# Which engine splits the row maxima of attention scores: GpSimd, or VectorE right behind the eighth maximum

## The chip, the cores and the metric

One core of a Trainium2 chip runs the whole program in one launch. The metric is the device time of one execution in microseconds (us). The engines are TensorE (PE in the rows; its weight loads are PEld), VectorE (DVE), ScalarE (ACT), GpSimd (POOL) and SyncE (SP, which here issues DMAs). Each runs its own instruction list in order and waits for the others by semaphores.

## The reference

A transformer block over 4 sequences of 512 tokens with 256 features: layer norm, then attention with 16 heads of 16 features, and beside it a mixture of 8 experts with one expert per token and room for 320 tokens each; both are added to the input.

```python
xn = _layernorm(x, axis=-1)
x = x + _L0_attn_ref(xn, Wqkv_w, Wqkv_b, out_w, out_b) + _L0_ffn_ref(xn, gate_weight, wi, wo)

# attention
qkv = hidden_states @ Wqkv_w.T + Wqkv_b                      # q, k, v: (b, s, 16 heads, 16)
scores = jnp.einsum('bthd,bshd->bhts', q, k) * softmax_scale
attn = jax.nn.softmax(scores, axis=-1)
ctx = jnp.einsum('bhts,bshd->bthd', attn, v).reshape(b, s, d)
return ctx @ out_w.T + out_b

# experts
gate_logits = tokens @ gate_weight.T                         # top-1 routing, first C tokens of each expert
h = jax.nn.gelu(jnp.einsum('ech,ehi->eci', dispatch_data, wi), approximate=False)
expert_out = jnp.einsum('eci,eih->ech', h, wo)
ans = jnp.einsum('tec,ech->th', combine_weights, expert_out)
```

All arrays are float32.

## The kernel before, in words

Products that need float32's precision are made from high and low parts: a value is rounded to a shorter format (the high part, `fp32r` in the rows), the rest is the low part, and TensorE sums products of parts. `hidden` of an expert is split like this by VectorE (L972), the experts' weights by ScalarE (high) and VectorE or GpSimd (low, L897 and L445).

The program has three stages. Up to about 122 us it normalises tokens, projects them and routes them to experts; then the experts run one after the other, up to about 215 us, with the maxima of attention groups 0 and 1 worked in between; then comes attention. This last stage is a loop over 16 groups `g`, each of 4 heads of one sequence (4 groups a sequence, 2 groups a "pair" that shares a block of projected columns). In iteration `g`, TensorE issues in a hand-written order:

- `scores(g, 0..7)`: eight steps of two matmuls (L1285), whose results ScalarE turns into probabilities (L756);
- `max_scores(g + 2, 0..7)`: the eight score blocks of the group after next, with tokens on the other axis (L1180). VectorE takes the negated maximum of each row (`reduce_max`, L946) into `negm`, 128x16 for a group;
- `weigh`: probabilities times values (L1301), and behind it turns (transposes, L1037) and the output projection (L1321).

Scores and maxima share a ring of three slots in PSUM. A step takes a slot only when the step three places ahead of it has been read out, by ScalarE (`s_exp`) or by VectorE (`s_red`). In that ring the first maximum (c0) of an iteration stands three places ahead of the iteration's third scores.

The maxima reach the scores as two extra rows of the stationary operand. For this, `split_max(g)` splits the 128x16 `negm` into a high and a low part, `mpart` (L503 a copy that rounds, L505 a subtraction). TensorE turns `mpart` (`turn_max`, L1037), ScalarE copies the result out of PSUM (L692), and SyncE sends it by DMA into `stack` (L397), where the scores of the next iteration need it. `turn_max(g + 1)` stands in iteration `g` between the third scores and the second half of a `weigh`; all that TensorE has behind it waits with it.

GpSimd's program in the attention stage, for each `g`, in order:

```python
copy_v(g + 1)                # values of the next group, waits for TensorE's weigh (s_pv)   L515
load_stack(p + 3)            # g = 2, 4, 6, 8: 12 DMA issues                               L475
gather(p), combine(p - 1)    # odd g: 4 indirect DMAs; multiply L550 and add L553, a batch
accumulate(...)              # adds a projected half to acc, waits for ScalarE's prj        L563
split_max(g + 2)             # waits for the eighth maximum (s_red)
add_bias(...)                # g = 0, 2, 9, 10                                             L494
```

with `load_stack(3)` and `combine(0)` in `g = 1`. `gather(0)` stands ahead of the loop and waits until the last expert's rows are in DRAM. `split_max(0)` and `split_max(1)` stand between GpSimd's work for the experts. On VectorE, an iteration is eight `reduce_max`, with `normalise(g - 1)` (L993, L998) behind the fifth.

Of the kernel before, what the change touches and what calls it, by code (L numbers as in the profile page):

```python
# [17 lines left out]
F32 = mybir.dt.float32  # L18
# [3 lines left out]
ALU = mybir.AluOpType  # L22
# [19 lines left out]
def transformer_block(nc, x_in, wqkv_in, bqkv_in, wo_in, bo_in, gate_in, wi_in, wout_in, out):  # L42
# [22 lines left out]
    GROUPS = B * H // HG  # L65
# [18 lines left out]
    with ctx:  # L84
# [64 lines left out]
        negm, at = place("negm", [P, 2, HG * TB], F32, at)  # L149
# [91 lines left out]
        s_wy, s_comb = sem("s_wy"), sem("s_comb")  # L241
# [172 lines left out]
        def _(pool):  # L414
# [75 lines left out]
            def add_bias(b):  # L490

                pool.wait_ge(s_bias, 1)
                tiles = slice(b * TB, (b + 1) * TB)
                pool.tensor_tensor(acc[:, tiles, :], acc[:, tiles, :], bias[:, :].unsqueeze(1).to_broadcast([P, TB, D]),  # L494
                                   ALU.add).then_inc(s_xb, 1)

            def split_max(g):

                u = g % 2
                pool.wait_ge(s_red, 8 * g + 8)  # L500
                if g > 1:
                    pool.wait_ge(s_mT, g - 1)
                pool.tensor_copy(mpart[:, u, 0, :], negm[:, u, :]).then_inc(s_mhi, 1)  # L503
                pool.wait_ge(s_mhi, g + 1)
                pool.tensor_tensor(mpart[:, u, 1, :], negm[:, u, :], mpart[:, u, 0, :].bitcast(F32), ALU.subtract  # L505
                                   ).then_inc(s_msplit, 1)

            def copy_v(g):

# [13 lines left out]
            for e in range(1, E - 1):  # L523
                expert(e)
                if e == 1:
                    load_stack(0, (1,))
                    load_ones(0)
                if e in (3, 4):
                    load_stack(1, (e - 3,))
                if e == 2:  # L530
                    pool.memset(vslot[:, :, :, :, HD:HD + 1], 1.0).then_inc(s_vz, 1)
                if e == 5:
                    pool.wait_ge(s_vz, 2)
                    copy_v(0)
                    split_max(0)
            copy_v(1)
            expert(E - 1)

# [7 lines left out]
            def combine(b):  # L546

                tiles = slice(b * TB, (b + 1) * TB)
                pool.wait_ge(d_gather[b], 16 * TB)
                pool.tensor_tensor(y_tok[:, tiles, :], y_tok[:, tiles, :],  # L550
                                   weight[:, tiles].unsqueeze(2).to_broadcast([P, TB, D]), ALU.mult).then_inc(s_wy, 1)
                pool.wait_ge(s_wy, b + 1)
                pool.tensor_tensor(acc[:, tiles, :], acc[:, tiles, :], y_tok[:, tiles, :], ALU.add).then_inc(s_comb, 1)  # L553
# [9 lines left out]
                pool.tensor_tensor(tiles, prj[:, half, :].rearrange("p (i d) -> p i d", i=2), tiles, ALU.add  # L563
                                   ).then_inc(s_acc, 1)

            split_max(1)
            wait_used(pool, 3, E - 1)
            for n in range(4, RING):
                pool.wait_ge(d_parts[n], 16)
# [5 lines left out]
            for g in range(GROUPS):  # L575
# [16 lines left out]
                    accumulate(p - 1, 0)  # L592
                if u == 0 and p >= 2:
                    accumulate(p - 2, 1)
                if g + 2 < GROUPS:
                    split_max(g + 2)
                if g in (0, 2, 9, 10):
                    add_bias((0, 2, 9, 10).index(g))
            accumulate(PAIRS - 2, 1)
# [188 lines left out]
        def _(dve):  # L788
# [151 lines left out]
            def reduce_max(g, c):  # L940

                dve.wait_ge(s_smax, 8 * g + c + 1)
                if c == 0 and g > 1:
# [2 lines left out]
                dve.tensor_reduce(negm[:, g % 2, c:HG * TB:8], ps[:, slot:slot + 2, :], AX_X, ALU.max,  # L946
                                  negate=True).then_inc(s_red, 1)

            def weights_of_tokens():

                chain(route, s_route, dve.tensor_scalar(keep[:], c_b[:], float(CAP), None, ALU.is_lt))
# [14 lines left out]
            def expert(e):  # L966
# [12 lines left out]
                    split_low(1, e + 1)  # L979
                for n in range(FIRST_OF[e], FIRST_OF[e + 1]):  # L980
                    reduce_max(*divmod(n, 8))


            for e in range(E):
# [16 lines left out]
            for g in range(GROUPS):  # L1001
                for c in range(8):
                    if g + 2 < GROUPS:
                        reduce_max(g + 2, c)
                    if g == 0 and c == 0:
                        rows_back(E - 1)
                    if g > 0 and c == 4:
                        normalise(g - 1)
            for half in range(2):
                t = slice(2 * half, 2 * half + 2)  # L1010
                dve.wait_ge(s_last_pt, half + 1)
# [419 lines left out]
```

## Time and profile before

| | |
|---|---|
| device time, median of 3 runs | 421.56 us (419.79 to 426.81) |
| the profiled execution's own time | 424.32 us |
| its span, first to last instruction | 422.4 us |
| mean granted clock of TensorE, share of full speed | 0.96 |
| busy: TensorE matmul | 379.5 us (90%) |
| busy: VectorE | 267.9 us (63%) |
| busy: ScalarE | 259.1 us (61%) |
| busy: GpSimd | 188.1 us (45%) |

Durations and starts come from the one profiled execution, the median from the runs. Busy shares are means over stages in which different engines are the limit; single stretches tell more. A row of the timeline gives start and duration in us, the engine, the line and operation, what it writes and reads, how many instructions were merged, and in brackets how long the engine had been idle and what ended that.

### The profile page before, as it was taken

Reading aid. Unit: us, or ns where it says so; the run is one execution under the profiler, and the core shown is the slowest. Engines: PE = TensorE matmul, PEld = TensorE weight load, DVE = VectorE, ACT = ScalarE, POOL = GpSimd, SP = SyncE. Lnnn points to the kernel's source line nnn. Section 1 sums busy time; section 2 is a strip of 40 time slices with the busy share of each in tenths; the row PEclk is TensorE's granted clock in tenths of the full one; section 3 lists DMA queues with packets and bytes.
Section 4 is the critical chain, followed back from the end, with each engine's and each line's share of the span. In section 5 each row is a group of like instructions: output and inputs, shape, how many; then the busy total and the mean of one; then the engine's idle time right before and its main releaser. Section 6 shows DMA issues by size and latency. Waiting matters only on the chain.

```text
span 422.4 us, 6634 instructions
## 1 busy us (share of the span) xinstructions
PE 379.5 (90%) x2517; PEld 249.4 (59%) x2517; DVE 267.9 (63%) x355; ACT 259.1 (61%) x348; POOL 188.1 (45%) x262
## 2 busy tenths in 40 slices
PE   5998971899999999999988889998999999998893
PEld 4977750899989898899953234343443434443332
DVE  4875750246375675855577958887888898885002
ACT  1467440358547374554747747778777777788760
POOL 2206636034822526232266976558688434111110
PEclk9799995699999999999999989999999999999988
DMA  6784799347873757622144762241925001000101
GB/s 213 234 314 176 264 347 394 108 135 203 228 237 102 224 151 205 212 62 90 34 107 131 152 135 56 75 104 39 197 57 135 19 3 51 3 1 3 51 2 50
DMA packets 35946, 56.01 MB, mean 133 GB/s; under 512 B 4350, under 2 KB 22796, under 8 KB 35916
## 3 DMA queue, kind: packets, MB, share of 16 engines
q1 hardware_dynamic: 27344, 34.22, 24.7%
q0 software_dynamic: 7344, 20.20, 19.0%
q10 hardware_dynamic: 1228, 1.19, 0.8%
q8 instruction: 20, 0.33, 0.3%
q14 instruction: 10, 0.08, 0.1%
HBM read 37.37 MB, written 17.83 MB: 131 GB/s over the span
## 4 chain that ended last, share of the span: by engine, by line
PE 62%; POOL 10%; DVE 8%; DMA 6%; ACT 6%; issue 5%; ACTq 0%; SPq 0%; POOLq 0%; DVEq 0%
PE ps L1301 10%; PE ps L1042 10%; PE ps L1044 9%; PE ps L1043 9%; PE ps L1037 8%; PE ps L1180 7%; PE ps L1285 5%; PE ps L1321 3%; ACT probs L756 3%; POOL xn L542 3%; DVE negm L946 3%; DVE wi_l L897 2%; POOL slots_scratch L455 2%; DMA xd_even<-slots_scratch 2%; DMA slots_scratch<-xn,to_slot 2%
## 5 line engine op out<-in xcount | busy, mean ns | idle before, releaser
L946 DVE TENSOR_REDUCE negm<-ps 128x2 f32<-128x1024 f32 x128 | 153.4, 1223 | 45.5 <-PE ps L1180 44.4
L756 ACT ACTIVATE probs<-ps 128x1024 f32<-128x1024 f32 x128 | 126.9, 1022 | 43.7 <-PE ps L1285 41.7
L445 POOL TENSOR_TENSOR wo_l<-raw_wo,wo_h 128x1024 fp32r<-128x1024 f32 x16 | 38.3, 2401 | 85.8 <-ACT wo_h L638 85.8
L1301 PE MATMUL ps<-probs,vslot 128*32 128x512 f32 (+1 forms) x640 | 72.8, 528 | 2.9 <-ACT poT L737 2.5
L1180 PE MATMUL ps<-stack 48*128 48x512 f32 x256 | 60.6, 468 | 2.6 <-DVE negm L946 1.0
L972 DVE TENSOR_TENSOR hidden<-g,hidden 128x640 fp32r<-128x640 f32 x32 | 31.9, 998 | 43.9 <-ACT hidden L707 43.9
L1285 PE MATMUL ps<-stack 50*128 50x512 f32 x256 | 53.8, 439 | 3.3 <-DVE negm L946 3.3
L475 POOL DMA_DIRECT2D stack<-parts_scratch x96 | 49.0, 524 | 2.5 <-PE ps L1044 1.3
L1180 PEld LDWEIGHTS ps<-stack 48*128 48x128 f32 x256 | 24.3, 186 | 38.8 <-DVE negm L946 14.6
L1042 PE MATMUL ps<-xdT_h,wi_h 128*128 128x320 f32 x128 | 42.0, 328 | 1.7 <-DVE xdT_l L902 1.7
L1042 PE MATMUL ps<-hidden,wo_h 128*128 128x320 f32 x128 | 41.5, 324 | 0.0
L1285 PEld LDWEIGHTS ps<-stack 50*128 50x128 f32 x256 | 24.2, 188 | 29.3 <-issue 14.3
L1044 PE MATMUL ps<-xdT_l,wi_h 128*128 128x320 f32 x128 | 40.7, 318 | 0.0
L1043 PE MATMUL ps<-xdT_h,wi_l 128*128 128x320 f32 x128 | 40.7, 318 | 0.0
L563 POOL TENSOR_TENSOR acc<-prj,acc 128x512 f32<-128x512 f32 x14 | 17.9, 1278 | 48.8 <-ACT prj L747 48.8
L1044 PE MATMUL ps<-hidden,wo_h 128*128 128x320 f32 x128 | 39.5, 309 | 0.0
L1043 PE MATMUL ps<-hidden,wo_l 128*128 128x320 f32 x128 | 39.5, 309 | 0.0
L701 ACT ACTIVATE g<-ps 128x640 f32<-128x640 f32 x32 | 22.6, 706 | 25.2 <-PE ps L1044 25.2
L1301 PEld LDWEIGHTS ps<-probs,vslot 128*32 128x32 f32 x640 | 13.0, 108 | 24.9 <-issue 19.4
L1042 PEld LDWEIGHTS ps<-xdT_h,wi_h 128*128 128x128 f32 x128 | 25.1, 196 | 3.1 <-issue 3.1
L455 POOL DMA_INDIRECT slots_scratch<-xn,to_slot x16 | 16.7, 1047 | 22.2 <-DVE to_slot L893 18.0
L1042 PEld LDWEIGHTS ps<-hidden,wo_h 128*128 128x128 f32 x128 | 24.0, 187 | 3.2 <-issue 2.7
(149 smaller groups left out, 604.3 us busy)
## 6 DMA issues: line engine op xcount, KB each, us to landing
stack<-parts_scratch POOLq DMA_DIRECT2D x96, 128.0 KB, 3.7
raw_wi<-in_L_ffn_wi SPq DMA_DIRECT2D x16, 512.0 KB, 4.5
raw_wo<-in_L_ffn_wo SPq DMA_DIRECT2D x16, 512.0 KB, 5.5
parts_scratch<-parts SPq DMA_DIRECT2D x16, 512.0 KB, 6.1
slots_scratch<-zeros POOLq DMA_DIRECT2D x1, 2560.0 KB, 16.3
acc<-in_L_attn_hidden_states SPq DMA_DIRECT2D x4, 512.0 KB, 5.0
expert_rows_scratch<-y_rows SPq DMA_DIRECT2D x8, 256.0 KB, 2.1
out<-acc SPq DMA_DIRECT2D x3, 512.0 KB, 2.9
```

Of the source, the lines that this page charges most:

```text
L445: pool.tensor_tensor(piece(k, wi_l, wo_l), piece(k, raw_wi, raw_wo), piece(k, wi_h, wo_h).bitcast(F32), ALU.subtract).then_inc(w_lo[k], 1)
L475: pool.dma_start(dst.bitcast(F32), src[half]).then_inc(d_stack[p % 4], 16)
L756: act.activation(probs[:, st, HP * pr:HP * pr + HP, :], ps[:, 2 * slot:2 * slot + 2, :], ACT.Exp, scale=SCALE).then_inc(s_exp, 1)
L946: dve.tensor_reduce(negm[:, g % 2, c:HG * TB:8], ps[:, slot:slot + 2, :], AX_X, ALU.max, negate=True).then_inc(s_red, 1)
L972: dve.tensor_tensor(hidden[:, tiles, LOW, :], g32[:, j % 2, :, :], hidden[:, tiles, HIGH, :].bitcast(F32), ALU.subtract).then_inc(s_gl, 1)
L1037: return pe.transpose(dst, src, identity)
L1042: pe.matmul(dst, wh, xh, start=first, stop=False)
L1043: pe.matmul(dst, wl, xh, start=False, stop=False)
L1044: return pe.matmul(dst, wh, xl, start=False, stop=last)
L1180: last = pe.matmul(ps[:, 2 * slot + half, :], head_pair(g, pr, half, False, MAX_ROW)[:, t * P:(t + 1) * P], head_pair(g, pr, half, True, M ...
L1285: last = pe.matmul(ps[:, 2 * (at % 3) + half, :], head_pair(g, pr, half, True, ROWS)[:, st * P:(st + 1) * P], head_pair(g, pr, half, False ...
L1301: last = pe.matmul(ps[32 * j:32 * j + 32, 6, col], vslot[:, u, st, j, :], probs[:, st, j, col], start=(st == 0), stop=(st == TB - 1 and ha ...
```

## The change

`split_max` moves from GpSimd's program to VectorE's. VectorE issues it right behind the eighth maximum of a group, both in the expert stage and at the end of an iteration of the attention loop. GpSimd loses its instructions and their waits; two waits are written into `add_bias` and `combine`, which keep in order what the split's place kept in order before.

```diff
@@ gpsimd
             def add_bias(b):
                 pool.wait_ge(s_bias, 1)
+                if b > 1:
+                    pool.wait_ge(s_comb, b + 1)
                 tiles = slice(b * TB, (b + 1) * TB)
...
-            def split_max(g):
-                u = g % 2
-                pool.wait_ge(s_red, 8 * g + 8)
-                if g > 1:
-                    pool.wait_ge(s_mT, g - 1)
-                pool.tensor_copy(mpart[:, u, 0, :], negm[:, u, :]).then_inc(s_mhi, 1)
-                pool.wait_ge(s_mhi, g + 1)
-                pool.tensor_tensor(mpart[:, u, 1, :], negm[:, u, :], mpart[:, u, 0, :].bitcast(F32), ALU.subtract
-                                   ).then_inc(s_msplit, 1)
...
                     copy_v(0)
-                    split_max(0)
...
                 pool.wait_ge(d_gather[b], 16 * TB)
+                if b < 2:
+                    pool.wait_ge(s_xb, b + 1)
...
-            split_max(1)
             wait_used(pool, 3, E - 1)
...
-                if g + 2 < GROUPS:
-                    split_max(g + 2)
                 if g in (0, 2, 9, 10):
                     add_bias((0, 2, 9, 10).index(g))
@@ vector
+            def split_max(g):
+                u = g % 2
+                dve.wait_ge(s_red, 8 * g + 8)
+                if g > 1:
+                    dve.wait_ge(s_mT, g - 1)
+                dve.tensor_copy(mpart[:, u, 0, :], negm[:, u, :]).then_inc(s_mhi, 1)
+                dve.wait_ge(s_mhi, g + 1)
+                dve.tensor_tensor(mpart[:, u, 1, :], negm[:, u, :], mpart[:, u, 0, :].bitcast(F32), ALU.subtract
+                                  ).then_inc(s_msplit, 1)
...
                     reduce_max(*divmod(n, 8))
+                    if n % 8 == 7:
+                        split_max(n // 8)
...
                     if g > 0 and c == 4:
                         normalise(g - 1)
+                if g + 2 < GROUPS:
+                    split_max(g + 2)
```

## Rows read from the trace of the kernel before

**Rows 1.** Engines' busy time (instructions), granted clock, DMA, in one attention iteration.
```profile
core 0: us, PE busy (x) PEld busy (x) DVE busy (x) ACT busy (x) POOL busy (x), PEclk, DMA share, GB/s
303.70:316.00 12.30, 11.79 (x87) 4.87 (x89) 10.84 (x11) 9.86 (x13) 8.66 (x8) 1.00 0.38 100
```

**Rows 2.** Who waited for whom, whole span: total us, times, longest us.
```profile
PE ps L1037 <- POOL mpart L505: 5.2, 4, 2.4
```

**Rows 3.** Timeline of TensorE at two turns of the split maxima.
```profile
244.07 0.27 PE L1037 MATMUL ps<-ident,mpart 128*32 128x128 f32 x1 [2.38 <-POOL mpart L505]
...
293.56 0.27 PE L1037 MATMUL ps<-ident,mpart 128*32 128x128 f32 x1 [0.85 <-POOL mpart L505]
```

**Rows 4.** Busy time by stretches, columns as in rows 1, behind the longest wait.
```profile
244.10:249.00 4.90, 4.90 (x29) 1.77 (x31) 2.36 (x2) 1.77 (x3) 3.77 (x8) 0.65 0.37 106
```

**Rows 5.** Timeline of VectorE, first operation of the normalisation in iterations 1 to 3.
```profile
235.44 0.25 DVE L993 RECIPROCAL rsum<-ps 128x16 f32<-128x16 f32 x1
...
250.56 0.25 DVE L993 RECIPROCAL rsum<-ps 128x16 f32<-128x16 f32 x1
...
262.43 0.25 DVE L993 RECIPROCAL rsum<-ps 128x16 f32<-128x16 f32 x1
```

**Rows 6.** VectorE's instructions by line and shape: busy us, mean ns, idle before.
```profile
L956 DVE TENSOR_TENSOR weight<-weight,keep 128x16 f32<-128x16 f32 x1 | 0.2, 176 | 0.0
L951 DVE TENSOR_SCALAR keep<-c_b 128x16 f32<-128x16 f32 x1 | 0.2, 167 | 0.0
```

**Rows 7.** Timeline around the end of iteration 10.
```profile
349.09 2.36 DVE L946 TENSOR_REDUCE negm<-ps 128x2 f32<-128x1024 f32 x2 [0.50 <-PE ps L1180]
...
349.33 1.28 POOL L563 TENSOR_TENSOR acc<-prj,acc 128x512 f32<-128x512 f32 x1 [6.29 <-ACT prj L747]
...
351.82 1.23 DVE L946 TENSOR_REDUCE negm<-ps 128x2 f32<-128x1024 f32 x1 [0.37 <-PE ps L1180]
...
353.11 0.50 PE L1285 MATMUL ps<-stack 50*128 50x512 f32 x2
```

**Rows 8.** Timeline around the end of iteration 9.
```profile
337.45 3.49 DVE L946 TENSOR_REDUCE negm<-ps 128x2 f32<-128x1024 f32 x3 [0.51 <-PE ps L1180]
...
337.69 1.28 POOL L563 TENSOR_TENSOR acc<-prj,acc 128x512 f32<-128x512 f32 x1 [2.15 <-ACT prj L747]
...
340.33 2.37 POOL L494 TENSOR_TENSOR acc<-acc,bias 128x1024 f32<-128x1024 f32 x1
...
341.19 0.39 PE L1285 MATMUL ps<-stack 50*128 50x512 f32 x2
```

**Rows 9.** Timelines of VectorE and GpSimd: two splits of `hidden` in the experts.
```profile
112.31 1.15 POOL L481 DMA_DIRECT2D stack<-ones_r  x2
112.44 0.83 DVE L972 TENSOR_TENSOR hidden<-g,hidden 128x640 fp32r<-128x640 f32 x1 [6.15 <-ACT hidden L707]
...
203.04 2.40 POOL L445 TENSOR_TENSOR wo_l<-raw_wo,wo_h 128x1024 fp32r<-128x1024 f32 x1 [4.92 <-ACT wo_h L638]
204.53 1.60 DVE L972 TENSOR_TENSOR hidden<-g,hidden 128x640 fp32r<-128x640 f32 x1 [0.67 <-ACT hidden L707]
```

**Rows 10.** Timeline of GpSimd, iterations 0 and 1.
```profile
228.89 0.96 POOL L542 DMA_INDIRECT xn<-expert_rows_scratch,from_slot  x1 [0.30 <-issue]
...
230.32 2.37 POOL L494 TENSOR_TENSOR acc<-acc,bias 128x1024 f32<-128x1024 f32 x1
...
239.16 1.91 POOL L550 TENSOR_TENSOR xn<-xn,weight 128x1024 f32<-128x1024 f32 x1
241.14 2.35 POOL L553 TENSOR_TENSOR acc<-acc,xn 128x1024 f32<-128x1024 f32 x1
```

**Rows 11.** Timeline of VectorE, last three maxima of iteration 1.
```profile
236.19 3.49 DVE L946 TENSOR_REDUCE negm<-ps 128x2 f32<-128x1024 f32 x3
```

**Rows 12.** Timeline of VectorE and GpSimd around the end of iteration 5.
```profile
288.57 3.49 DVE L946 TENSOR_REDUCE negm<-ps 128x2 f32<-128x1024 f32 x3 [0.51 <-PE ps L1180]
...
289.37 2.37 POOL L553 TENSOR_TENSOR acc<-acc,xn 128x1024 f32<-128x1024 f32 x1
...
291.70 1.28 POOL L563 TENSOR_TENSOR acc<-prj,acc 128x512 f32<-128x512 f32 x1
```

## The prediction, made before the change was run

> **What bounds the kernel now.** Times named by a number of three digits and two decimals are microseconds from the start of the trace; an iteration g is one pass of the attention loop over the 16 groups of heads. I read the table by stretches first. In an ordinary iteration, here a stretch of 12.30 us, TensorE is busy for 11.79 us of it, VectorE for 10.84, GpSimd for 8.66 [rows 1]. So what counts is what makes TensorE stand still. The list of who waited for whom comes next: among small waits for VectorE and ScalarE there is one large one that belongs to this change. Four times TensorE's turn of the split maxima waits for GpSimd's `mpart`, together 5.2 us, the longest 2.4 us [rows 2]. Two of the four stand in the timeline [rows 3]; a third, in iteration 8, is like the 0.85 us one, and the rest, about 1.1 us, is in iteration 1. In each, GpSimd is late since other work stands ahead of `split_max` in its program: the gathers in its iteration 0, the combine of a batch in 1, 5 and 7. In the other groups GpSimd itself is the one that waits, and the split is done before TensorE asks for it.
>
> The longest wait costs more than itself. Behind it the granted clock is 0.65 over 4.9 us, so part of that stretch ran at 1.2 instead of 2.4 GHz [rows 4]. Between the normalisations of iterations 1 and 2 lie 15.12 us, between the next two 11.87 us [rows 5]: 3.25 us more, of which 2.38 us are the wait and 0.9 us the clock.
>
> **The change part by part.** *Removed:* GpSimd's 32 split instructions and its waits for the eighth maximum. If nothing else moved, this gives 5.2 us of waits and 0.9 us of clock, 6.1 us.
>
> *Added to VectorE:* in each of 16 groups a copy and a subtraction of 128x16 elements, each waiting for the one ahead of it. VectorE has such shapes already: 167 ns for an operation with one input tensor and 176 ns with two [rows 6]. With the gaps that is about 0.4 us per group. The first two splits lie in the expert stage, where the next maximum waits for TensorE anyway and nobody needs `mpart` before the end of the stage: nothing. Behind the other 14 stands the first maximum (c0) of the next iteration, whose slot TensorE needs for the third pair of scores of that iteration, with the next turn right behind. When an even iteration ends, VectorE is idle 0.37 us ahead of c0 [rows 7], which swallows the split. When an odd one ends, c0 follows at once, ends at 340.94, and the scores come at 341.19 [rows 8]: 0.25 us of room, so 0.15 us is lost at each of the six such ends (1, 3, 5, 7, 9, 11), 0.9 us in all. Uncovered, it would be 0.4 us each.
>
> *A second cost, who else holds the memory.* The subtraction reads two tensors in SBUF, as `hidden`'s split (L972) does. That one takes 0.83 us while GpSimd issues DMAs beside it, but 1.60 us when GpSimd's subtraction L445 is under way: it then ends 0.69 us behind L445's end [rows 9]. All seven such meetings in the experts look like this, so VectorE waits out the whole GpSimd instruction. Reductions and normalisations, which read PSUM, show nothing of it. For the copy there is no meeting in this trace. Its price lies between nothing and the same wait. The nearest rows are the 167 and 176 ns: the difference of 9 ns is what 8 elements take at the pace of a maximum (1024 elements in 1.13 us back to back), so the one-input form took two elements at a time and probably reads over both paths [rows 6, 8]. I take it as blocked.
>
> The Trainium skill ("SBUF — State Buffer", section "Who interferes with whom") says that a copy or cast can use VectorE's second port pair, which GpSimd shares, and that whoever issues second then waits for the whole instruction. By that rule the sum is the one for a blocked copy, by a reading that leaves the copy free it is the one of the first rival; no row here shows a copy in that position.
>
> *Moved on GpSimd:* without the wait for the eighth maximum its program runs on, `add_bias` above all. Its DMA issues and gathers stay where they were, since `copy_v` ahead of them still waits for TensorE. The two added waits, for `s_comb` in `add_bias` and `s_xb` in `combine`, name instructions that are earlier in the same program by an iteration or more (the third combine two iterations ahead of the third bias): nothing.
>
> Now the meetings, in order. I write T for the end of the blocking GpSimd instruction. If only the subtraction waited, c0 starts at about T+0.1, takes 1.23 and lets the scores go 0.06 later [rows 7]: T+1.4. A copy that waits too puts the subtraction 0.2 later: T+1.6.
>
> Iteration 1: the gathers end at 229.85 in any case, as they follow the last expert's rows out of DRAM. `add_bias` then starts at 229.85 instead of 230.32, and everything up to the combine is 0.45 earlier: its multiplication 238.7 to 240.6, its sum to 243.05 [rows 10]. The eighth maximum, the last of three from 236.19, ended at 239.68 [rows 11] and now ends some 0.85 earlier, 238.8, as the 1.1 us wait is gone. So the copy comes 0.1 us behind the start of the multiplication, waits to 240.6, and while the subtraction waits for the copy the sum takes its turn, to 243.1. Scores at 244.5, the turn 0.35 behind at 244.8, against 244.07 before: +0.7 us, with the 1.1 us already in it and the slow clock as before.
>
> Iterations 5 and 7: the eighth maximum ends near 290.9 (the second of three from 288.57), under the combine's sum (289.37 to 291.74), behind which `accumulate` follows to 292.97 [rows 12]. With the copy let in between, T is 293.05, scores 294.4, turn 294.75, against 293.56: +1.2 us, twice.
>
> Iteration 9: `add_bias` used to wait for the split and ran from 340.33. Now it follows `accumulate`, which ended at 338.97, and runs to 341.3, while the eighth maximum ends at 339.8 [rows 8]. T+1.6 is 342.9 against 341.19: +1.7 us. Iteration 10: the same, `accumulate` ends at 350.6, the bias at 352.95, the eighth maximum at 351.45; 354.5 against 353.11: +1.4 us [rows 7]. In iteration 2 the bias is over when the maximum ends; in the rest `accumulate` is.
>
> Sum: 0.7 + 2 x 1.2 + 1.7 + 1.4 + 0.15 for each of iterations 3 and 11 = +6.5 us. Bounds: five meetings, each placed to about 0.3 us, 1.5 us either way, and 1.8 us more if the two stands of 1.9 us in iterations 5 and 7 cost the clock as the 2.38 us one did (0.85 us did not). The profiled execution took 424.32 us, 1.9 us beyond its span, and lies 2.8 us above the median; the waits are the same few events, so I add the sum to the median: 421.56 + 6.5 = 428.1 us, by itself 426.5 to 430.5.
>
> **The rivals.** *First: the copy is free, or VectorE gets in between two GpSimd instructions, so each split waits for one instruction only.* Iteration 1: T = 240.6, turn at 242.35 instead of 244.07, and no slow clock: -1.7 - 0.9. Iterations 5 and 7: -0.1 each; 9: T+1.4, +1.5; 10: +1.2; 0.3 for the others. Sum about +0.1: 421.7 us. For it: the subtraction, waiting first, has the older claim; against: the copy's 167 ns.
>
> *Second, to the other side: nothing so small is held up.* Then the removed 6.1 us stand against 0.9 us of later first maxima: -5.2, 416.4 us. It decides from the point where a 16-element subtraction finds its way between GpSimd's accesses; against it are all seven L972 rows, which were held from their first element on.
>
> *Third: a mixture,* iteration 1 as in the first rival and the rest as forecast, 425 us.
>
> **How the numbers follow.** Forecast 0.45, first rival 0.27, second 0.17, mixture 0.11. Predicted 428.1 us. To hold eight in ten the second rival must be inside: 415.5 to 430.5 us. Two per cent, about what a measurement of this kernel can tell from no change, are 8.4 us: slower than 430.0 needs the forecast with both clock losses and a little more (0.12), faster than 413.1 needs more than there is to remove (0.02), within 0.86.
>
> **What would show it.** In the timeline after: no turn of `mpart` waits for GpSimd. VectorE's subtraction into `mpart` should last 0.18 us in most groups, and 1 us or more in iterations 1, 5, 7, 9 and 10, ending within 0.1 us of the end of a GpSimd instruction; the copy likewise, or not (first rival). TensorE's third scores then wait for `negm` over 1 us in the iteration behind each of these. If all the `mpart` rows last under 0.2 us, the second rival holds. I am wrong in the size if GpSimd's order of `add_bias` against the eighth maximum is other than worked out here, or if the copy is let through beside a GpSimd instruction.

## The result, and the profile of the changed kernel

The changed kernel takes 430.82 us (median of four runs, 429.75 to 432.46), the kernel before, run beside it, 424.13 us. The ratio is 1.0245 with a 95% interval from 1.018 to 1.031: slower, though the interval leaves open whether by 2%. Runs more than 1.5% above the shortest of the same kernel count as slow and stay out of the ratios (not out of the medians), so that the kernel before enters with 419.79 and 421.56 us and without 426.70 and 426.81 us. By the ratio the change costs about 10 us; 6.5 were forecast. The forecast was 428.1 us, its range ended at 430.5. In the profiled executions the spans are 428.0 and 422.4 us.

First, who waited for whom over the whole span (total us, times, longest us). No wait of TensorE for `mpart` is left; the 5.2 us of [rows 2] are gone. In their place the scores wait for the maxima. The same wait came to 3.3 us in nine pieces before, the longest 0.6 us:

```profile
PE ps L1289 <- DVE negm L935: 10.5, 14, 1.7
```

The next fence has VectorE's two new lines (the copy is L944, the subtraction L946), 16 times each: shortest, median and longest, in ns. The subtraction's median of 176 ns is that of the two-input form in [rows 6], the copy's 175 is 8 ns above the one-input form there; the longest are seven to nine times as long.

```profile
L944 DVE CAST mpart<-negm x16: 174/175/1492, 160.2 to 394.3; 128x16 fp32r<-128x16 f32 x16
L946 DVE TENSOR_TENSOR mpart<-negm,mpart x16: 174/176/1197, 160.9 to 394.5; 128x16 fp32r<-128x16 f32 x16
```

Where they are long is read from the timelines of VectorE, GpSimd and TensorE, here around the end of iteration 5, the place of [rows 12] (start and duration in us; in brackets the idle time before and what ended it):

```profile
284.31 2.36 DVE L935 TENSOR_REDUCE negm<-ps 128x2 f32<-128x1024 f32 x2 [0.50 <-PE ps L1184]
285.11 2.38 POOL L545 TENSOR_TENSOR acc<-acc,xn 128x1024 f32<-128x1024 f32 x1
...
286.70 0.82 DVE L944 CAST mpart<-negm 128x16 fp32r<-128x16 f32 x1
...
287.45 1.27 POOL L555 TENSOR_TENSOR acc<-prj,acc 128x512 f32<-128x512 f32 x1
287.56 1.19 DVE L946 TENSOR_TENSOR mpart<-negm,mpart 128x16 fp32r<-128x16 f32 x1
...
288.67 2.34 DVE L935 TENSOR_REDUCE negm<-ps 128x2 f32<-128x1024 f32 x2
...
289.94 0.49 PE L1289 MATMUL ps<-stack 50*128 50x512 f32 x2 [1.72 <-DVE negm L935]
290.36 0.28 PE L1041 MATMUL ps<-ident,mpart 128*32 128x128 f32 x1
```

Read it from GpSimd. Its sum ends at 287.49, and so does the copy (287.52). While the subtraction waited for the copy's semaphore, `accumulate` began at 287.45; it ends at 288.72, the subtraction at 288.75. Only then comes the first maximum of the next iteration, and TensorE's scores behind it, after standing still for 1.72 us. The turn at 290.36 no longer waits for the split itself.

At the end of iteration 9, the place of [rows 8], the copy alone is held, by `add_bias`, which no longer waits for the split. Iteration 10 has the same picture at 355.62 (1.49 us):

```profile
338.39 2.36 DVE L935 TENSOR_REDUCE negm<-ps 128x2 f32<-128x1024 f32 x2 [0.51 <-PE ps L1184]
338.63 1.28 POOL L555 TENSOR_TENSOR acc<-prj,acc 128x512 f32<-128x512 f32 x1 [2.16 <-ACT prj L736]
339.87 2.37 POOL L496 TENSOR_TENSOR acc<-acc,bias 128x1024 f32<-128x1024 f32 x1
...
340.78 1.49 DVE L944 CAST mpart<-negm 128x16 fp32r<-128x16 f32 x1
342.30 0.18 DVE L946 TENSOR_TENSOR mpart<-negm,mpart 128x16 fp32r<-128x16 f32 x1
...
343.67 0.49 PE L1289 MATMUL ps<-stack 50*128 50x512 f32 x2 [1.37 <-DVE negm L935]
```

In iteration 1, the place of [rows 10, 11], the subtraction found its way between the two instructions of the combine (GpSimd's multiplication ends at 238.95, its sum, which waits for the multiplication by a semaphore, starts at 239.02):

```profile
237.04 1.91 POOL L542 TENSOR_TENSOR xn<-xn,weight 128x1024 f32<-128x1024 f32 x1
237.53 1.45 DVE L944 CAST mpart<-negm 128x16 fp32r<-128x16 f32 x1
239.02 0.18 DVE L946 TENSOR_TENSOR mpart<-negm,mpart 128x16 fp32r<-128x16 f32 x1
239.02 2.39 POOL L545 TENSOR_TENSOR acc<-acc,xn 128x1024 f32<-128x1024 f32 x1
```

The stretches behind the stand of 289.94 show what it drew after it (busy us and instructions of PE, PEld, DVE, ACT, POOL; granted clock, DMA share, GB/s). Ahead of the stand the clock was at its upper level (1.00 from 286 to 289); in the stretch behind it the granted clock is 0.54, close to the lower of its two levels, 1.2 GHz:

```profile
289.00:292.00 3.00, 2.06 (x15) 1.15 (x17) 2.16 (x3) 1.47 (x3) 0.43 (x2) 0.89 0.00 0
292.00:295.00 3.00, 3.00 (x16) 0.73 (x12) 2.21 (x2) 1.21 (x3) 3.00 (x6) 0.54 0.46 141
295.00:298.00 3.00, 3.00 (x22) 1.22 (x20) 2.21 (x4) 2.00 (x3) 3.00 (x7) 1.00 0.99 212
```

So the time is best split by iterations. The table gives the us from the first operation of the normalisation in one iteration to that in the next, as worked out in [rows 5], for both profiled executions; the kernel called filler is experiment e3.

| from, to | 1, 2 | 3, 4 | 5, 6 | 7, 8 | 9, 10 | 10, 11 | 11, 12 | 14, 15 |
|---|---|---|---|---|---|---|---|---|
| before | 15.12 | 11.65 | 12.43 | 12.39 | 11.64 | 12.03 | 11.66 | 12.25 |
| after | 12.66 | 11.98 | 15.01 | 15.01 | 14.83 | 14.68 | 11.98 | 11.26 |
| filler (e3) | 12.61 | 11.97 | 13.64 | 13.64 | 13.29 | 13.29 | 11.97 | 11.25 |

Up to iteration 14 the others agree within 0.04 us. Four iterations are longer by 2.58, 2.62, 3.19 and 2.65 us, 11.0 us together, and two by 0.33; iteration 1 is shorter by 2.46. Ahead of the first of these marks the changed kernel is 2.19 us earlier, 1.1 of which is the wait that the prediction placed there; the rest is within what executions differ by, as in the repeat of the changed kernel below the mark stands another 1.67 us earlier. The last 1.5 us (iteration 14 and the end) don't go with the change: the kernel before ran part of them at a lower clock in its profiled execution (0.69 from 400 to 405), one of the experiments with the split on VectorE (e8) had the long end again, 12.59 us from 14 to 15, and the one with the split on GpSimd (e4) had the short one, 11.25. 11.0 + 0.65 - 2.46 - 2.19 - 1.5 = 5.5 of the 5.6 us between the two spans. That this is less than the 10 us of the ratio goes with the pair of executions: the one of the kernel before took 424.32 us, that of the changed kernel, with 429.75, is the shortest of its four.

### The profile page after: what moved, and what is told of

The parts are those of the page before. It is cut to its first block, busy times and chain, and to the rows that moved or that the text cites. A ratio compares the mean times of both kernels' runs of the same rounds, so it can differ in the third digit from the quotient of the medians.

```text
span 428.0 us, 6638 instructions
## 1 busy us (share of the span) xinstructions
PE 383.5 (90%) x2517; PEld 250.3 (58%) x2517; DVE 280.7 (66%) x387; ACT 258.5 (60%) x348; POOL 181.8 (42%) x230
## 3 DMA queue, kind: packets, MB, share of 16 engines
q10 hardware_dynamic: 1228, 1.19, 0.8%
HBM read 37.37 MB, written 17.83 MB: 129 GB/s over the span
## 4 chain that ended last, share of the span: by engine, by line
PE 66%; DVE 14%; ACT 6%; DMA 5%; issue 4%; POOL 2%; ACTq 0%; DVEq 0%
PE ps L1305 12%; PE ps L1046 9%; PE ps L1184 9%; PE ps L1048 8%; PE ps L1047 8%; PE ps L1041 8%; DVE negm L935 7%; PE ps L1289 6%; PE ps L1325 4%; ACT probs L745 3%; DVE wi_l L886 2%; POOL slots_scratch L455 2%; DMA xd_even<-slots_scratch 2%; DMA slots_scratch<-xn,to_slot 2%; DMA b_rows<-in_L_attn_Wqkv_b 2%
## 5 line engine op out<-in xcount | busy, mean ns | idle before, releaser
L1305 PE MATMUL ps<-probs,vslot 128*32 128x512 f32 (+1 forms) x640 | 74.8, 541 | 3.2 <-ACT poT L726 2.5
L1184 PE MATMUL ps<-stack 48*128 48x512 f32 x256 | 61.5, 475 | 2.6 <-DVE negm L935 1.0
```

Source lines behind the costliest of these rows:

```text
L1184: last = pe.matmul(ps[:, 2 * slot + half, :], head_pair(g, pr, half, False, MAX_ROW)[:, t * P:(t + 1) * P], head_pair(g, pr, half, True, M ...
L1305: last = pe.matmul(ps[32 * j:32 * j + 32, 6, col], vslot[:, u, st, j, :], probs[:, st, j, col], start=(st == 0), stop=(st == TB - 1 and ha ...
```

## Experiments

Each was run beside the kernel before on its chip, whose median was 421.96 us (e1 to e4), 423.08 (e5 to e8), 423.63 (e9, e10 and the repeat) and 422.58 us (e11). Theory 1 is that of the prediction, a split that GpSimd's instructions hold; the rival is named in each. Lines of code inserted by an edit shift the numbers of the lines below them.

**e1: the three later biases behind the split**

```
                     accumulate(p - 2, 1)
+                if g in (2, 9, 10):
+                    pool.wait_ge(s_msplit, g + 3)
                 if g in (0, 2, 9, 10):
                     add_bias((0, 2, 9, 10).index(g))
```

> The changed kernel, with GpSimd made to wait for VectorE's split of the same iteration before the biases of iterations 2, 9 and 10, so that these three biases stand where they stood before. Theory 1 (a GpSimd instruction that reads SBUF holds up the split, and TensorE's stand of over 1 us then costs clock as well): the two iterations behind 9 and 10, 14.8 and 14.7 us in the changed kernel, fall to 11.7 to 12.1 us, 5.5 us less in all than the changed kernel; both mpart instructions there last under 0.2 us. Theory 2 (the two more instructions in VectorE's queue are what costs, whatever GpSimd does): no difference over 0.5 us. Theory 3 (only the stand itself costs, the clock falls for another reason): 3 us less, and the granted clock stays under 1 in these iterations.

Measured: 429.69 us, ratio 1.017 (1.012 to 1.022). From 9 to 10 and from 10 to 11 the iterations took 12.00 us instead of 14.83 and 14.68, so the bias is what held the copy there. The total doesn't follow, since the profiled execution has a new meeting in iteration 0, with the first bias, which was left free, and since from 5 to 6 it took 16.21 us where the first profile had 15.01:

```profile
226.60 0.96 POOL L532 DMA_INDIRECT xn<-expert_rows_scratch,from_slot  x1 [0.30 <-issue]
...
226.97 3.02 DVE L948 TENSOR_TENSOR mpart<-negm,mpart 128x16 fp32r<-128x16 f32 x1
227.59 2.36 POOL L496 TENSOR_TENSOR acc<-acc,bias 128x1024 f32<-128x1024 f32 x1
...
231.18 0.49 PE L1291 MATMUL ps<-stack 50*128 50x512 f32 x2 [2.81 <-DVE negm L937]
```

The subtraction was held from inside a gather to the end of the bias behind it, and TensorE stood for 2.81 us. In the changed kernel's profile the same subtraction, inside the gather ahead of that, took 0.18 us. So the meeting of iteration 0 comes about in some executions only.

**e2 and e5: every large instruction of GpSimd behind the split.** e2 adds to e1 the same wait ahead of the combine in iterations 1, 5 and 7; e5 the one ahead of the first bias too:

```
                     load_stack(3)
+                    pool.wait_ge(s_msplit, g + 3)
                     combine(0)
...
                 if u == 1 and 2 <= p <= B:
+                    if p < B:
+                        pool.wait_ge(s_msplit, g + 3)
                     combine(p - 1)
...
+                if g in (0, 2, 9, 10):
+                    pool.wait_ge(s_msplit, g + 3)
                 if g in (0, 2, 9, 10):
                     add_bias((0, 2, 9, 10).index(g))
```

> As the kernel before this one in the list, and in iterations 1, 5 and 7 the combine too waits for VectorE's split, so that no GpSimd instruction with SBUF input is under way at any split in the attention stage. Theory 1: no mpart instruction over 0.2 us, the iterations behind 5 and 7 fall from 15.0 to 12.1 us, the time lies 11 to 12 us under the changed kernel and about 5 us under the kernel before (the 6.1 us of waits and clock that the move removes, less 0.9 us for first maxima that come later). Theory 2: at most 0.5 us under the changed kernel. If combine, now later, makes something else late (values or stacks for later groups), some of the 5 us is missing and a wait of TensorE for GpSimd shows it.

> As e2 (all combines and three biases behind the split), and the first bias, in iteration 0, also waits for the split of that iteration. In e1's trace the subtraction of iteration 0 was held 3.02 us by that bias, in the traces of the changed kernel, e2 and e3 it was not: it depends on when maxima and gathers fall in an execution. Theory 1 with this fifth meeting: e2's times of 420.8 to 421.6 us (4 of 12) go, all lie at 416 to 418.5 us. If e2's longer times come from something else: they stay, one in three.

Measured: e2 417.57 us, ratio 0.992 (0.988 to 0.996); e5 416.87 us (416.28 to 417.89), ratio 0.987 (0.983 to 0.991). VectorE does exactly what it does in the changed kernel. Only GpSimd's order against it differs, and the time is below that of the kernel before. Four of e2's twelve runs were at 420.8 to 421.6 us, none of e5's six; that fits the first bias's meeting, but six runs are few and none of those four was profiled. In e5's trace the longest copy of the attention loop takes 0.18 us (the 731 ns stand in the expert stage, where nobody waits), and iterations 5 and 7 take 11.97 us where the changed kernel took 15.01:

```profile
L949 DVE CAST mpart<-negm x16: 174/175/731, 159.8 to 380.9; 128x16 fp32r<-128x16 f32 x16
L951 DVE TENSOR_TENSOR mpart<-negm,mpart x16: 174/175/178, 160.5 to 381.1; 128x16 fp32r<-128x16 f32 x16
```

That settles the rival that VectorE simply has too much to do: 0.4 us per group on VectorE is not what costs. The wait is paid by GpSimd, whose combine stood 4.05 us for the split in iteration 5, and nobody waited for it.

**e3: matmuls without use in the four stands**, to take the clock out of the sum. The helper repeats a matmul of constants into a scratch part of PSUM; the outputs are not touched.

```
                 max_scores(g + 2, 1)
+                if g in (6, 8, 10, 11):
+                    if u == 1:
+                        pe.wait_ge(s_cTh, p)
+                    else:
+                        pe.wait_ge(s_prj, 2 * p - 3)
+                    keep_warm(20, 7)
                 scores(g, 2)
```

> The changed kernel, with 20 small matmuls (128x128 of ones, into a PSUM bank that is free there) between the second maximum and the third scores of iterations 6, 8, 10 and 11, where TensorE stands for the held split. It changes nothing of the meetings themselves. Theory 1: the stand is the same, but the granted clock stays at 1.00 in these four iterations and each gets 1.2 to 1.4 us shorter: about 5 us under the changed kernel. If the clock falls for another reason than TensorE standing still: still 0.88 to 0.89, and the time the same or up to 1 us longer.

The six runs fall in two groups: 423.82 and 424.15, and 429.6 to 431.99 us; the ratio of 1.012 (1.003 to 1.021) leaves out the longest, the median of all six is 430.5 us. The profile is of the 423.82 run, and there the splits are held as before (286.45 0.81 us and 287.30 1.20 us, and so on) but the clock stays at its upper level:

```profile
289.00:292.00 3.00, 2.44 (x25) 1.02 (x26) 2.32 (x3) 1.71 (x4) 0.68 (x2) 1.00 0.00 0
292.00:295.00 3.00, 3.00 (x26) 1.17 (x26) 2.73 (x3) 1.48 (x2) 3.00 (x7) 1.00 0.58 160
```

By the table the four iterations are shorter than after's by 1.37, 1.37, 1.54 and 1.39 us: 5.7 us that the lower clock cost. What is left against the kernel before is 1.21, 1.25, 1.65 and 1.26 us, the waits alone. The 429.6 to 432 us runs had a lower clock over the whole program (mean 0.960 to 0.967 against 0.974 and 0.975), but where isn't known, as none of them was profiled.

**e4: the rival way to remove the wait, on GpSimd alone.** In the kernel before, GpSimd's split moves up behind `copy_v`, and the first gather behind the first split.

```
             pool.wait_ge(d_y, 32 * E)
-            gather(0)
             for g in range(GROUPS):
...
                     copy_v(g + 1)
+                if g + 2 < GROUPS:
+                    split_max(g + 2)
+                if g == 0:
+                    gather(0)
...
-                if g + 2 < GROUPS:
-                    split_max(g + 2)
```

> The kernel before, the split on GpSimd, but in each iteration right behind copy_v and ahead of the gathers, stack loads, combine, accumulate and bias (the first gather too follows the first split). Rival account of the move: what VectorE gives is only that the split isn't queued behind GpSimd's other work, and an order on GpSimd gives the same. Then the four waits of 5.2 us and the clock of 0.9 us go, with nothing added on VectorE: 5 to 6 us under the kernel before. If GpSimd's work of an iteration doesn't fit between two splits (about 10.6 us of some 12), the split comes late again in iterations 2, 6 and 8 and the gain is under 2 us.

Measured: 419.84 us, ratio 0.996 (0.993 to 1.000). All waits for `mpart` are gone. But a new wait came up. The stack DMAs of iteration 6 stand behind the split that ends it, 5.8 us behind the normalisation of that iteration, where they had been 3.4 us ahead of it, and `accumulate` behind them ends at 305.16. SyncE's program has the output DMA of the first batch (L406), which waits for that sum, ahead of the small DMAs of the row maxima for iteration 8. ScalarE had these rows ready at 300.61; SyncE issued them 5.0 us later, at 305.61, against 0.03 us later in the kernel before (307.26 and 307.29):

```profile
297.69 2.64 POOL L475 DMA_DIRECT2D stack<-parts_scratch  x5 [0.41 <-issue]
...
300.36 0.25 ACT L693 ACTIVATE mrow<-ps 32x128 fp32r<-32x128 f32 x1
...
303.85 1.31 POOL L563 TENSOR_TENSOR acc<-prj,acc 128x512 f32<-128x512 f32 x1
...
305.19 0.38 SPq L406 DMA_DIRECT2D out<-acc  x1
305.61 2.73 SPq L397 DMA_DIRECT2D stack<-mrow  x4
...
309.56 0.50 PE L1286 MATMUL ps<-stack 50*128 50x512 f32 x2 [1.78 <-DMA stack<-mrow]
```

From 7 to 8 that took 14.26 us, with a granted clock of 0.51 from 311 to 314. With 11.66 us there, as it took from 5 to 6, the profiled 418.01 us would be about 415.4, an estimate; e5's profiled execution took 416.38. So these runs don't show that the split has to go to VectorE: an order on GpSimd that leaves SyncE's waits alone was not run.

**e6 and e7: single meetings.** e6 has only the waits ahead of the four biases, e7 is e3 with a wait ahead of the first bias.

```
                 if g in (0, 2, 9, 10):
+                    pool.wait_ge(s_msplit, g + 3)
+                if g in (0, 2, 9, 10):
                     add_bias((0, 2, 9, 10).index(g))
```

```
                     accumulate(p - 2, 1)
+                if g == 0:
+                    pool.wait_ge(s_msplit, g + 3)
                 if g in (0, 2, 9, 10):
```

> As e1, and the first bias waits too: none of the four biases can meet a split, only the combines of iterations 1, 5 and 7 do. Theory 1: the profiled execution has no mpart instruction over 0.2 us in iterations 0, 9 and 10; the time is 5.5 to 6 us under the changed kernel where that met no first bias, 424 to 425 us, and e1's times of 429.5 to 431 us are gone. Theory 2 (VectorE's own extra work): as the changed kernel, 430 us.

> As e3 (20 small matmuls where TensorE stands in iterations 6, 8, 10 and 11), and the first bias waits for the split of iteration 0. e3 gave 424 us in two executions and 430 to 432 in four, and its profiled one, at 424, kept the clock at 1.00 in the four iterations. If the first bias's meeting makes the others: all at 423.5 to 425 us, 6 us under the changed kernel, whose stands are the same. If the filler fails to hold the clock in some executions: still two groups of times.

Measured: e6 425.56 us, ratio 1.007 (1.004 to 1.011). The combine's meetings are left, with the same holds (0.84 and 1.20 us, 0.81 and 1.19 us), but the iterations behind them took 16.37 and 16.13 us, not 15.01: here the clock fell for longer (0.57, 0.50 and 0.79 in three stretches of 3 us from 290.00). One stand of the same length thus cost 1.4 us of clock in one execution and 2.7 in another. e7: 426.48 us in one broad group (423.71 to 430.69), ratio 1.008 (1.004 to 1.011), so the first bias alone doesn't explain e3's two groups. In its profile the four filled iterations are as in e3, but the copy of iteration 1 was held for 1.83 us, TensorE stood 1.63 us with the granted clock at 0.50 over 241 to 247 behind it, and that iteration took 15.67 us:

```profile
238.04 1.91 POOL L542 TENSOR_TENSOR xn<-xn,weight 128x1024 f32<-128x1024 f32 x1
238.15 1.83 DVE L946 CAST mpart<-negm 128x16 fp32r<-128x16 f32 x1
```

**e8 and e9: the split behind the next first maximum.** At the ends of odd iterations c0 comes later by the split. Starting from e5, e8 puts the split behind c0 at all of them, e9 only at those of iterations 1, 3, 9 and 11 (its lists are (2, 4, 10, 12) and (1, 3, 9, 11)).

```
                         normalise(g - 1)
+                    if c == 0 and g % 2 == 0 and 0 < g < GROUPS - 2:
+                        split_max(g + 1)
-                if g + 2 < GROUPS:
+                if g + 2 < GROUPS and (g % 2 == 0 or g + 3 == GROUPS):
                     split_max(g + 2)
```

> As e5, but where an odd iteration ends VectorE takes the first maximum of the next iteration (c0) ahead of the split; where an even one ends the split stays in front, in the 0.37 us in which VectorE is idle there. In e2 the iterations behind an odd one take 11.97 us against 11.65 us in the kernel before, 0.32 us more (0.15 was predicted), six times. If that is c0 coming later: 11.65 us again, and 1.5 to 2 us under e5. If the split is now too late for the turn behind the third scores (0.3 us of room by the rows): a wait of TensorE for VectorE's mpart, and less gain or none.

> The split stands behind the first maximum of the next iteration at the ends of iterations 1, 3, 9 and 11, and behind the eighth at those of 5 and 7, where the copy of the kernel before this one was held for 1.2 us while GpSimd issued its stack DMAs. Theory 1 (a split behind the next first maximum is worth 0.31 us at an odd end, and only the two ends at which GpSimd issues stack DMAs spoil it): iterations 4, 10 and 12 11.66 us long, 6 and 8 12.0, no high or low part of the group loop over 0.3 us, and 416.87 - 3 x 0.31 = 415.9 us. Theory 2 (the place behind the first maximum meets something of GpSimd's wherever it stands, in another execution elsewhere): at least one part of 1.2 us or more, with an iteration of 13 us or longer behind it, and 418 to 420 us.

Measured: e8 420.08 us, ratio 0.994 (0.990 to 0.997). The iterations across odd ends are 11.65 to 11.66 us long again, as in the kernel before; the split ahead of c0 had cost 0.32 us at each. But at the ends of 6 and 8 the copy is now held for 1.2 us, with 13.01 and 14.43 us behind:

```profile
292.18 6.17 POOL L475 DMA_DIRECT2D stack<-parts_scratch  x12
296.49 1.20 DVE L949 CAST mpart<-negm 128x16 fp32r<-128x16 f32 x1
...
298.34 1.30 POOL L555 TENSOR_TENSOR acc<-prj,acc 128x512 f32<-128x512 f32 x1
```

These are even ends, where the split stands behind the eighth maximum as in e5; what differs is when it comes. No tensor instruction of GpSimd is near; it is issuing DMAs. In e5 the copy came at 296.94, half a microsecond ahead of the end of the same issuing, and took 0.17 us. The stands of TensorE behind the two holds are alike, but only the second is followed by the lower clock:

```profile
299.09 0.51 PE L1296 MATMUL ps<-stack 50*128 50x512 f32 x2 [0.88 <-DVE negm L940]
...
323.77 0.50 PE L1296 MATMUL ps<-stack 50*128 50x512 f32 x2 [0.89 <-DVE negm L940]
```

```profile
299.00:302.00 3.00, 2.84 (x25) 1.11 (x25) 2.31 (x4) 2.30 (x4) 2.01 (x3) 1.00 1.00 170
326.00:329.00 3.00, 3.00 (x14) 0.92 (x12) 1.88 (x2) 0.94 (x2) 2.92 (x2) 0.51 0.03 8
```

e9 leaves the ends of 5 and 7 as they were in e5, and is the fastest version: 415.12 us (414.22 to 416.12), ratio 0.980 (0.976 to 0.984), with 11.66 us across the ends of 3, 9 and 11 and no part of a split over 0.25 us in the attention loop.

**e10 and e11: the DMAs behind the split.** e8, with a wait ahead of the stack DMAs of iterations 6 and 8: in e10 for the split `g + 2`, in e11 for the next.

```
+                    if g in (6, 8):
+                        pool.wait_ge(s_msplit, g + 3)
                     load_stack(p + 3)
```

> All odd ends have the split behind the next first maximum, and GpSimd waits for it before it issues the stack DMAs of iterations 6 and 8. Theory 1 (what held the two copies for 1.2 us was GpSimd's own issuing of the DMAs): both copies take 0.17 us, iterations 6 and 8 are 12.0 us long, and the time is 416.87 - 5 x 0.31 = 415.3 us. Theory 2 (it was something else at that place, the data that the DMAs bring in or ScalarE's and TensorE's traffic): the two copies are still held for about 1.2 us, and the time stays near 420.1.

> In the run before this one the wait ahead of the stack DMAs of iterations 6 and 8 named the split at the start of the same iteration, which was long done, so GpSimd issued them at 292.18 us as without it. Here it names the split at the end of the same iteration, whose copy was held. Theory 1 (GpSimd's own issuing of the DMAs held the two copies for 1.2 us): the issuing starts behind the split, both copies take 0.17 us, iterations 6 and 8 are 12.0 us long, and the time is 416.87 - 5 x 0.31 = 415.3 us, unless the accumulation or the copy of V that stand behind the issuing come too late for TensorE. Theory 2 (something else at that place held them): the two copies still take about 1.2 us with iterations of 13.0 and 14.4 us, and 418 to 420 us.

e10's wait named a split long done, so it is e8 once more: 418.16 us, ratio 0.988 (0.982 to 0.993), copies held for 1.21 and 1.22 us at the same places. It says that these two meetings come again, and nothing on the question. e11: 422.49 us, ratio 0.999 (0.996 to 1.003). With the issuing behind the split, both copies take 0.17 and 0.18 us. So it was GpSimd's issuing that held them, or the transfers that it starts, which moved with it. The time does not follow, by what was seen in e4: the row maxima were ready at 301.25 and SyncE, held by the output DMA that waits for `accumulate`, issued them at 306.30.

```profile
297.37 0.17 DVE L951 CAST mpart<-negm 128x16 fp32r<-128x16 f32 x1
...
298.38 6.17 POOL L475 DMA_DIRECT2D stack<-parts_scratch  x12 [5.27 <-DVE mpart L953]
...
305.87 0.38 SPq L406 DMA_DIRECT2D out<-acc  x1
306.30 2.77 SPq L397 DMA_DIRECT2D stack<-mrow  x4
...
310.83 0.79 PE L1298 MATMUL ps<-stack 50*128 50x512 f32 x2 [2.39 <-DMA stack<-mrow]
```

The iteration from 7 to 8 took 17.83 us, 5.9 more than in e9, with the granted clock at 0.50 from 312 to 321. GpSimd's program, later by the wait, also met the next split: from 340.24 the copy was held 0.39 us by the combine's sum and the subtraction 1.19 us by `accumulate` behind it, TensorE's turn waited 1.02 us for `mpart`, and the iteration from 9 to 10 took 12.63 us, 1.0 more than in e9. The expectation had named late comers on GpSimd, and not the row maxima.

**The changed kernel once more**, on the chip of e9 and e10.

> The changed kernel once more, beside the kernel before and the other two on one chip. Theory 1 (the meetings are set by the two kernels' order of work): the copies and subtractions at the ends of iterations 5, 7, 9 and 10 are held as in the first profile (0.8 and 1.2 us, 0.8 and 1.2, 1.5, 1.5), the four iterations behind them are 14.7 to 15.0 us long, and the time is 429 to 432 us. Theory 2 (some of the four come about by chance, as those of iterations 0 and 1 do): at least one of the four is missing, and the time differs by about 2.7 us for each.

Measured: 431.82 us, ratio 1.020 (1.016 to 1.025); e9 beside it took 415.12 us. The four meetings came again with the same holds (0.81 and 1.20, 0.81 and 1.19, 1.49, 1.49 us), iteration 1's too (1.14 us, without a fall of the clock). Two of the four iterations were longer than expected, 16.42 and 16.07 us, the others 14.75 and 14.69. Against e3's lengths the clock cost 2.78, 2.43, 1.46 and 1.40 us here, 8.1 us. Behind the first of these stands, which ends in the first of the stretches:

```profile
287.00:290.00 3.00, 2.09 (x13) 0.73 (x15) 1.99 (x2) 1.12 (x2) 0.07 (x1) 0.70 0.00 0
290.00:293.00 3.00, 3.00 (x14) 0.80 (x14) 2.36 (x2) 1.67 (x3) 2.75 (x6) 0.50 0.31 94
293.00:296.00 3.00, 3.00 (x22) 1.65 (x18) 0.91 (x1) 0.58 (x1) 3.00 (x7) 0.67 0.97 223
```

## Why the prediction missed, step by step

*The removed waits:* right. The 5.2 us of waits for `mpart` are gone, and the kernel that keeps only this gain (e5) is 1.3% faster than the kernel before.

*VectorE's own time:* hidden at even ends, as worked out (12.00 to 12.04 us across those without a meeting, in both kernels). At odd ends it was taken as 0.15 us and measured 0.32 (11.98 against 11.66). All of the added 0.4 us but 0.08 comes through: the 0.25 us of room ahead of the scores was not there. At the two odd ends without a meeting that is 0.3 us more than forecast.

*The copy is blocked:* right, in place of the free copy of the first rival. Six copies of the attention loop were held, each until 0.03 to 0.04 us behind the end of a GpSimd instruction. By the Trainium skill ("SBUF — State Buffer", section "Who interferes with whom") a copy or cast can use the pair of ports that GpSimd shares; the 0.82 us copy that ended with GpSimd's sum is the row that the prediction lacked. The reason that the prediction gave did not show, though: it read a one-input form that is 9 ns shorter than a two-input one, and the copy itself takes 175 ns where it is not held, against the subtraction's 176. So the price was right, on a premise that the copy doesn't bear out. The second rival, that nothing so small is held, is out.

*GpSimd's order and the five meetings:* right in place. All five stand in the trace with the blockers named, but for the sum in iteration 1. For the waits alone the prediction had 1.2, 1.2, 1.7 and 1.4 us for iterations 5, 7, 9 and 10, and e3 measures 1.21, 1.25, 1.65 and 1.26.

*Iteration 1:* wrong, in the direction of the third rival. The subtraction slipped in as the sum began, T was 238.95 and not the sum's end, TensorE's stand 1.24 us, and the clock did not fall: the turn stood at 240.81, where +0.7 on 244.07 was forecast, 2.2 us of the difference lying ahead of the iteration. What the prediction had wrong is "the sum takes its turn". The sum waits for the multiplication by a semaphore and started 0.07 us behind its end, and in all five executions that have this meeting (both of the changed kernel, e3, e6, e7) the subtraction passed there in 0.17 to 0.18 us. In iterations 5 and 7 it is the sum that holds the copy and `accumulate` that follows; this one starts 0.03 to 0.06 us ahead of the sum's recorded end, and all twelve subtractions there, in these five executions and in e1, were held for 1.19 to 1.20 us. So the gap behind the first blocker goes with the outcome; no run changed the gap. "In iteration 2 the bias is over when the maximum ends" was wrong too (the copy was held for 0.70 us), at no cost: 11.91 against 11.87 us.

*The step that failed is the clock.* The prediction priced a stand of TensorE at its own length, kept 1.8 us in the bounds for iterations 5 and 7, and nothing for the two behind the biases. The nearest rows were the 2.38 us stand, with 0.9 us of clock behind it, and the 0.85 us one, with none (1.00 from 295 to 298) [rows 3, 4]. The stands turned out at 1.72, 1.70, 1.37 and 1.17 us, all four were followed by the lower clock, and it cost 5.7 us in the first profile and 8.1 in the second, by the difference to the profiled execution of e3: as much as the waits (5.4 us) and more. Nor does the length of a stand set the price, as the forecast's bound had it: in e8 two stands of 0.88 and 0.89 us were followed by 1.00 and by 0.51, and so in e10 (0.87 and 0.89 us, 1.00 and 0.53).

With -2.46 us in iteration 1 instead of a loss, the two misses partly cancel, and by that luck the time lies only 2.7 us above the forecast and 0.3 above the range. What ran is the order of the third rival (chance 0.11, 425 us), and the 5.7 us of clock are what lies between its 425 and the measured 430.8.

*What stays open:* why e3 with its fillers has two groups of times, why one stand is followed by the lower clock and another of its length isn't, and why the same stand costs 1.4 us of clock in one execution and 2.8 in another.

## What to carry to other kernels

Moving a small operation from GpSimd to VectorE paid here only when GpSimd's long instructions were ordered away from it as well: the same move was 2% slower as it stood, 1.3% faster with seven waits of GpSimd, and 2% faster with a better place at four ends. An operation of 0.17 us that two engines' shared access can hold is to be priced at the longest instruction that may be under way on the other engine, and a second one that waits for it at one more, if that engine's next instruction follows without a gap. Where TensorE's next work waits for it, the stand is to be priced with the slow stretch that may follow, here as much again. A wait that is put in front of one engine's DMA issues also delays what stands behind them in its program, and through it the queue of a third engine: in e4 and e11 SyncE held ready row maxima back for 5 us, since an output DMA that waited for GpSimd's late sum stood ahead of them.

## What the runs showed of the hardware

GpSimd need not be computing to hold VectorE. A copy of 0.17 us took 1.20 us in the midst of GpSimd's issuing of stack DMAs (e8, twice, and e10, twice), and 0.17 us once the issuing, with its transfers, was moved (e11); a subtraction that came inside a gather was not let through before the bias behind it had ended (e1, 3.02 us). Yet ten other copies that fall into such issuing in the attention loops of e2, e5 and e8 to e11 pass in 0.17 to 0.21 us (e5 at 296.94). They began in the tenth or a later one of the twelve issues, the four that were held in the ninth; why that matters is open. The Trainium skill ("SBUF — State Buffer", section "Who interferes with whom") says that the shared pair is locked for a whole instruction and that issue order decides; the holds behind tensor instructions agree (1.49 us under a bias of 2.37). The first hold under DMA issues ends at 297.69, inside an issue that the trace has from 297.31 to 297.84, so there the recorded end of an instruction is not what freed VectorE.

A stand of 1.17 us in TensorE's work was followed by the lower clock (0.67 over 361 to 364), one of 1.24 us in iteration 1 was not (1.00 over 240 to 246), nor were the four of the profiled execution of e3, in which TensorE was given matmuls (1.00 in all four iterations). In e8 a stand of 0.89 us was (0.51 over 326 to 329) and one of 0.88 us was not (1.00 over 299 to 302). So in these runs the length of a stand alone doesn't tell whether the clock falls.
